# Two-layer attention and convolution network on eight cores: the large attention on 64x64 tiles of TensorE

### Which function is being tuned?

```python
# layer 0: attention over 4096 positions against 1024 pooled keys, plus x
beta = softmax(einsum('bcs,bct->bst', theta(x), maxpool(phi(x))), axis=-1)
x = gamma * w_o @ einsum('bct,bst->bcs', maxpool(g(x)), beta) + x
# layer 1
def pam(x, ...):                      # the large attention: L = 4096 queries, 4096 keys, 8 channels
    q = einsum('oc,ncl->nlo', wq, xf) + bq
    k = einsum('oc,ncl->nol', wk, xf) + bk[:, None]
    attn = softmax(einsum('nlo,nom->nlm', q, k), axis=-1)
    v = einsum('oc,ncl->nol', wv, xf) + bv[:, None]
    return gamma * einsum('ncm,nlm->ncl', v, attn) + x
p = bn_relu(conv3x3(x, w_pam1)); p = pam(p, ...);  p = bn_relu(conv3x3(p, w_pam2))
c = bn_relu(conv3x3(x, w_cam1)); c = cam(c, ...);  c = bn_relu(conv3x3(c, w_cam2))
out = w_out @ (p + c) + b_out
```

### What does the change do?

Keys of even blocks of 512 lie on partitions 0 to 63 and of odd blocks on 64 to 127; queries lie on both halves. All matmuls of the large attention that read keys or probabilities use 64 rows and, but for the first chunk's units, 64 columns. A pair of score tiles takes one key tile of each half. The weighing splits the 128 keys of a tile into row halves, which accumulate in two banks (`acc[:, 0]` and `acc[:, 1]`); ScalarE copies one, VectorE adds them, and the even and odd tiles are added by a mix of two products. Seven copies of the channels are left, and the first 8 rows of each half hold the row of maxima, which TensorE makes on both halves in `work[:, 0]` and ScalarE copies twice. The ring of units has two banks where it had three, and the ones' sums go into it too. The token strings are new. The exponentials wait for `duo_ready` where they waited for `quad_ready`. The first chunk's units come in pairs, and the next image is loaded in four parts.

```diff
-UNIT_TAPS = (9, 12, 15)
+UNIT_TAPS = (6, 11, 15)
-PE_STEP1 = ("u0 s0 u1 p u0 s1 u1 s2 u0 u1 s3 w0 u0 u1 S w1 u0 s4 T u1 s5 u0 w2 A u1 u0 w3 u2 s6 s7 u1 u0 u2 w4 w5 "
-             "u1 s8 u0 s9 u2 w6 u0 s10 u1 u2 s11 w7 u0 m1 u2 w8 w9 u0 u2 s12 u1 s13 u0 w10 w11 u1 s14 u0 u2 s15 "
-             "w12 w13 r1 w14")
-ACT_STEP1 = "r e0 k e1 e2 e3 e4 e5 e6 e7 e8 e9 e10 e11 y e12 e13 e14 e15"
-DVE_STEP1 = "u u u u k u u u u u n0 u n1 u n2 u u c n3 u u u u u u u u u u u u y u u u u u u u f"
+PE_STEP1 = ("u0 u1 s0 p s1 s2 w0 u0 u1 s3 w1 u1 S0 u1 s4 w2 u1 T u1 s5 w3 A0 u0 u1 s6 w4 u0 u1 s7 w5 u0 u1 s8 w6 "
+             "u0 u1 s9 w7 m1 u0 u0 s10 w8 u0 u0 s11 w9 u1 u0 u1 s12 w10 u0 u1 u0 s13 w11 u1 u0 u1 s14 w12 u0 u1 u0 "
+             "s15 w13 r w14")
+ACT_STEP1 = "r e0 k e1 e2 e3 e4 e5 e6 e7 e8 e9 y e10 e11 e12 e13 e14 e15"
+DVE_STEP1 = "u u k u u u u u n0 u n1 c u n2 u u n3 u u u u u u u y u u u u u u u u u u u u u u f"
...
+        def key_block(kc):
+            h = C * (kc % 2)
+            return keys1[h:h + C, chunk(kc // 2)]
+
+        def pair_tiles(q):
+            i, j = q % QT, q // QT
+            return 2 * j * QT + i, (2 * j + 1) * QT + i
...
@@ split_queries (GpSimd) @@
-                nc.gpsimd.tensor_tensor(q1[C:P, chunk(c)], rest[C:P, c % 2, :], second[C:P, c % 2, :],
-                                        ALU.subtract).then_inc(queries_split, 1)
+                for h in (0, C):
+                    last = nc.gpsimd.tensor_tensor(q1[h:h + C, chunk(c)], rest[C:P, c % 2, :], second[C:P, c % 2, :],
+                                                   ALU.subtract)
+                last.then_inc(queries_split, 1)
...
@@ max_unit (TensorE) @@
-                halves(bank, q1[:, c * CHUNK + lt * P:c * CHUNK + (lt + 1) * P],
-                       keys1[:, kc * CHUNK:(kc + 1) * CHUNK]).then_inc(smax_ready, 1)
+                halves(bank, query_tile(c, lt, kc), key_block(kc)).then_inc(smax_ready, 1)
...
@@ mix @@
-                    last = mm(mix_bank(c)[0:C, :], proj_p[:, :], pc[:, chunk(c - 1)])
+                    mm(mix_bank(c)[0:C, :], proj_p[:, :], pc[:, chunk(c - 1)], stop=False)
+                    last = mm(mix_bank(c)[0:C, :], proj_v[:, :], normed[:, :], start=False)
...
@@ score_pair @@
-                        last = halves(work[:, t % 4, :], keys1[:, t * P:(t + 1) * P], q1[:, chunk(c)])
+                        h, own = C * (t % 2), pair_tiles(q)[t % 2] % QT
+                        last = halves(work[:, t % 4, :], key_block(pair_tiles(q)[t % 2] // QT)[:, own * P:(own + 1) * P],
+                                      q1[h:h + C, chunk(c)])
...
@@ weigh_pair @@
-                    h = C * (t % 2)
-                    w, bank = (gt[:, t, :], par) if layer == 0 else (pt_ct[:, t, 0:C], 0)
-                    last = mm(acc[h:h + C, bank, :], w, probs[:, t % 8, :], start=(q == 0),
-                              stop=(q == PAIRS[layer] - 1))
+                    o = C * (t % 2)
+                    if layer == 0:
+                        last = mm(acc[o:o + C, par, :], gt[:, t, :], probs[:, t % 8, :], start=first, stop=final)
+                    else:
+                        for h in (0, 1):
+                            r = slice(C * h, C * h + C)
+                            last = mm(acc[o:o + C, h, :], pt_ct[r, pair_tiles(q)[t % 2], 0:C], probs[r, t % 8, :],
+                                      start=first, stop=final)
...
@@ row (ScalarE), copy_num, take_num @@
-                    nc.scalar.copy(q1[0:2, chunk(c)], ring[0:2, bank, :]).then_inc(row_in, 1)
+                    for h in (0, C):
+                        last = nc.scalar.copy(q1[h:h + 2, chunk(c)], work[h:h + 2, 0, :])
+                    last.then_inc(row_in, 1)
...
-                nc.scalar.copy(half_num[:, :], acc[C:P, 0, :]).then_inc(num_half, 1)
+                nc.scalar.copy(odd_num, acc[:, 1, :]).then_inc(num_half, 1)
...
-                v.tensor_tensor(wnum[C:P, :], acc[0:C, 0, :], half_num[:, :], ALU.add).then_inc(num_taken, 1)
+                v.tensor_tensor(wnum[:, :], acc[:, 0, :], odd_num, ALU.add).then_inc(num_taken, 1)
...
@@ exponentials @@
-                        act.wait_ge(quad_ready, quad_no(b, c, g) + 1)
+                        act.wait_ge(duo_ready, group_no(b, c, g) + 1)
...
@@ normalise1 (VectorE) @@
-                    v.tensor_tensor(pc[C:P, chunk(c)], wnum[C:P, :], inv[C:P, :], ALU.mult).then_inc(u_ready, 1)
+                    v.tensor_tensor(normed[:, :], wnum[:, :], inv[:, :], ALU.mult).then_inc(u_ready, 1)
```

More of the change, by code:

```diff
@@ L58 @@
 STEPS = 2 * NCH
-POOL_QUADS = (NCH - 1) * GROUPS + GROUPS // 2
+POOL_GROUPS = (NCH - 1) * GROUPS + GROUPS // 2
+QUADS = GROUPS - len(DUO_GROUPS)
+EVEN_QUADS = sum(g not in DUO_GROUPS for g in range(0, GROUPS, 2))
+POOL_QUADS = (NCH - 1) * QUADS + EVEN_QUADS
+DVE_QUADS = QUADS - EVEN_QUADS
 AHEAD = 5
@@ L136, in plan_ring1 @@
     return plan
-RING1 = plan_ring1()
+RINGS1 = [plan_ring1(first) for first in (False, True)]
+FIRST_VISITS = {2: (((0, 0), (1, 0)), ((2, 0), (3, 0)))}
+FIRST_VISITS.update({c: (((0, c - 2), (2, c - 3)), ((1, c - 2), (3, c - 3))) for c in range(4, NCH)})
+FIRST_VISITS[3] = (((0, 1), (1, 1)),)
+FIRST_VISITS[4] = (((0, 2), (2, 1)), ((1, 2), (3, 1)))
+FIRST_VISITS[NCH - 1] += (((2, NCH - 3), (3, NCH - 3)),)
+FIRST_LATE = tuple((lt, kc) for kc in (NCH - 2, NCH - 1) for lt in range(QT))
+FIRST_ORDER = tuple(u for c in range(2, NCH) for visit in FIRST_VISITS[c] for u in visit) + FIRST_LATE
 CAM_EXP = 2
-CAM_UNITS = (0, 1, 2, 3, 7, 8)
+CAM_UNITS = (0, 1, 2, 3, 5, 6)
 (BN1_G, BN1_B, BN1_M, BN1_V, BN2_G, BN2_B, BN2_M, BN2_V, B_QK, B_V, B_OUT, GAMMA0, GAMMA_PA, GAMMA_CA,
@@ L325, in pair_no, with group_no @@
             return b * PAIRS_ALL + c * PAIRS[layer] + (layer * NCH * PAIRS[0] + q)
+        def group_no(b, c, g):
+            return b * POOL_GROUPS + c * GROUPS + (g if c < NCH - 1 else (g + 1) // 2)
         def quad_no(b, c, g):
-            return b * POOL_QUADS + c * GROUPS + (g if c < NCH - 1 else (g + 1) // 2)
+            some = range(0, g, 1 if c < NCH - 1 else 2)
+            return b * POOL_QUADS + c * QUADS + sum(i not in DUO_GROUPS for i in some)
         def step_no(b, layer, c):
@@ L651, in weigh_pair @@
                     pe.wait_ge(num_taken, b * NCH + (c + 1))
+                first, final = q == 0, q == PAIRS[layer] - 1
                 for t in (2 * q, 2 * q + 1):
-                    h = C * (t % 2)
-                    w, bank = (gt[:, t, :], par) if layer == 0 else (pt_ct[:, t, 0:C], 0)
-                    last = mm(acc[h:h + C, bank, :], w, probs[:, t % 8, :], start=(q == 0),
-                              stop=(q == PAIRS[layer] - 1))
+                    o = C * (t % 2)
[6 more added lines that the diff above has]
+                                      start=first, stop=final)
                 last.then_inc(probs_used, 1)
             def sum_quads(b, c):
[L662 to L672, removed]
+                whole = c < NCH - 1
+                pe.wait_ge(duo_ready, group_no(b, c, GROUPS - 1 if whole else GROUPS - 2) + 1 + 2)
+                pe.wait_ge(quad_ready, quad_no(b, c, GROUPS))
+                if not whole:
+                    pe.wait_ge(odd_duo_ready, (b + 1) * (GROUPS // 2))
+                    pe.wait_ge(odd_quad_ready, (b + 1) * DVE_QUADS)
+                for g in range(SLOTS):
                     j = 32 * (g % 4)
-                    last = mm(acc[j:j + 32, 1, :], ones[:, :], quads[:, g, :], start=(g < 4), stop=(g >= 4))
+                    last = mm(sum_bank(c)[j:j + 32, :], ones[:, :], quads[:, g, :], start=(g < 4), stop=(g >= SLOTS - 4))
                 last.then_inc(ones_done, 1)
@@ L680, in total @@
                 pe.wait_ge(sum_taken, b * NCH + c + 1)
-                mm(acc[C:P, 1, 0:CHUNK // 32], fold_sums[:, :], inv_t[:, 0:CHUNK:32]).then_inc(total_ready, 1)
+                for h in (0, C):
+                    last = mm(sum_bank(c)[h:h + C, 0:CHUNK // 32], fold_sums[:, :], inv_t[:, 0:CHUNK:32])
+                last.then_inc(total_ready, 1)
             def attend0(b, c):
@@ L712, in ring_free @@
                 def ring_free(user):
[L714 to L724, removed]
+                    had = RINGS1[not before][user][1]
+                    if had == "sum":
+                        pe.wait_ge(total_taken, b * NCH + c)
+                    elif had == "attn":
+                        pe.wait_ge(cam_w_ready, b + 1)
                     elif had == "mix":
                         pe.wait_ge(mix_split, mix_no(b, c) + 1)
-                    elif nxt:
+                    elif had is not None and nxt:
                         pe.wait_ge(max_done, tile_no(b, 1, c + 1, had + 1 + 2))
@@ L769, in attend1 @@
                         pe.wait_ge(attn_ready, b + 1)
[L770 removed]
+                        ring_free("attn")
+                        mm(ring_bank(c, "attn")[:, 0:C], attn[:, :, :].rearrange("c a d -> c (a d)"), idn[0:C, 0:C])\
                             .then_inc(attn_t_ready, 1)
```

(86 more changed lines are left out.)

128 lines of the change are left out of this document (71 added, 57 removed).

### What did one profiled run look like?

One profiled execution on the slowest core, in us unless ns is written; L12 is line 12 of the kernel. 1 busy time (PEld: TensorE's weight loads), 2 busy tenths in 40 slices (PEclk: granted clock), 3 DMA queues, 4 the chain that ended last, 5 costly groups with the idle time before them and its releaser, 6 DMA issues.

```text
span 978.2 us, 12808 instructions; the slowest of 8 cores (974.3 to 978.2 us)
## 1 busy us (share of the span) xinstructions
PE 886.3 (91%) x4908; PEld 419.7 (43%) x4916; DVE 683.0 (70%) x1088; ACT 496.7 (51%) x616; POOL 548.0 (56%) x330
## 2 busy tenths in 40 slices
PE   5999999798899889879989989989899899889897
PEld 2443465343334334324654436554333334333364
DVE  8689367878777777745677865678777777775543
ACT  6466522355455455445646663235455546445532
POOL 8523411589889888853211233119889888887500
PEclk9799999899999999999999999989999999999999
DMA  4000100000000000000000000000000000000001
GB/s 102 1 0 1 44 1 1 1 1 1 1 2 1 1 1 1 2 1 0 17 16 12 0 1 1 1 1 1 1 1 1 1 1 1 1 2 1 1 11 33
DMA packets 3196, 6.45 MB, mean 7 GB/s; under 512 B 1152, under 2 KB 1408, under 8 KB 3072
## 3 DMA queue, kind: packets, MB, share of 16 engines
q1 hardware_dynamic: 2912, 5.60, 2.6%
q10 hardware_dynamic: 224, 0.04, 0.0%
HBM read 3.54 MB, written 2.10 MB: 6 GB/s over the span
## 4 chain that ended last, share of the span: by engine, by line
PE 64%; DVE 28%; ACT 3%; issue 3%; POOL 1%; DMA 0%; another core or an unknown queue 0%; ACTq 0%
PE acc L539 30%; PE work L539 20%; PE ring L539 13%; DVE mx L1301 10%; DVE mx L1346 3%; DVE pc L1391 2%; DVE keys L1594 2%; DVE mx_cols L1316 1%; ACT coarse L1004 1%; ACT probs L1078 1%; DVE y_pad L1408 1%; DVE c_pad L1412 1%; DVE inv L1364 1%; DVE upper_lower L1374 1%; PE acc L847 1%
## 5 line engine op out<-in xcount | busy, mean ns | idle before, releaser
L1078 ACT ACTIVATE probs<-work 128x1024 f32<-128x1024 f32 x320 | 316.2, 1022 | 273.6 <-PE work L539 254.9
L1301 DVE TENSOR_REDUCE mx<-ring 128x1 f32<-128x512 f32 x414 | 272.8, 687 | 106.3 <-PE ring L539 100.6
L481 POOL TENSOR_TENSOR duos<-probs 128x1024 f32<-128x1024 f32 x120 | 282.6, 2355 | 79.6 <-ACT probs L1078 51.9
L539 PE MATMUL acc<-probs,pt_ct 128*64 128x512 f32 x1024 | 260.8, 598 | 3.7 <-ACT probs L1078 2.1
L539 PE MATMUL ring<-keys,qall 128*64 128x512 bf16 (+1 forms) x756 | 168.0, 390 | 14.3 <-DVE mx L1301 7.2
L488 POOL TENSOR_TENSOR quads<-duos 128x512 f32<-128x512 f32 x120 | 158.2, 1318 | 37.4 <-PE acc L539 29.0
L539 PE MATMUL work<-qall,keys 128*64 128x512 bf16 x1024 | 160.9, 387 | 0.0
L539 PEld LDWEIGHTS acc<-probs,pt_ct 128*64 128x64 f32 x1024 | 76.1, 137 | 80.1 <-issue 52.3
L539 PEld LDWEIGHTS ring<-keys,qall 128*64 128x64 bf16 (+1 forms) x764 | 54.1, 109 | 117.0 <-DVE mx L1301 66.5
L539 PEld LDWEIGHTS work<-qall,keys 128*64 128x64 bf16 x1024 | 69.1, 112 | 70.8 <-issue 40.4
L539 PE MATMUL work<-y_pad,w 128*128 128x512 f32 x288 | 89.1, 449 | 2.2 <-DVE y_pad L1399 2.2
(11 more groups left out here) (146 smaller groups left out, 912.0 us busy)
## 6 DMA issues: line engine op xcount, KB each, us to landing
out<-quads SPq DMA_DIRECT2D x16, 128.0 KB, 2.4
x_in<-in_x SPq DMA_DIRECT2D x4, 256.0 KB, 5.2
x_in<-in_x SPq DMA_DIRECT2D x1, 1024.0 KB, 8.7
pc<-in_w_c SPq DMA_DIRECT2D x1, 576.0 KB, 6.0
pc<-in_w_c2p SPq DMA_DIRECT2D x1, 288.0 KB, 6.3
pc<-in_w_c2c SPq DMA_DIRECT2D x1, 288.0 KB, 7.3
idn<-in_ident SPq DMA_DIRECT2D x1, 64.0 KB, 5.8
wi<-in_w_in ACTq DMA_DIRECT2D x1, 32.0 KB, 4.1
```

The source lines that it names most:

```text
L481: nc.gpsimd.tensor_tensor(duos[:, :, :], probs[:, slot:slot + 2, :], probs[:, slot + 2:slot + 4, :], ALU.add).then_inc(duo_ready, 1)
L539: return nc.tensor.matmul(o, a, r, start=start, stop=stop)
L1078: nc.scalar.activation(probs[:, s % 8:s % 8 + 2, :], work[:, s % 4:s % 4 + 2, :], ACT.Exp).then_inc(exp_done, 1)
L1301: v.tensor_reduce(mx[:, par, lt, kc:kc + 1], ring[:, bank, :] if isinstance(bank, int) else bank, AX.X, ALU.max).then_inc(max_done, 1)
```

### How fast was the old version?

| | |
|---|---|
| time, median of 3 runs | 980.03 us (979.94 to 982.13) |
| profiled execution, its own time | 980.04 us |
| span in its profile | 978.2 us |
| spans of the 8 cores | 974.3 to 978.2 us |
| busy in the span | PE 886.3 us (91%), DVE 683.0 us (70%), POOL 548.0 us (56%), ACT 496.7 us (51%) |
| PE matmuls, weight loads | 4908, 4916 |
| chain that ended last | PE 64%, DVE 28%, ACT 3%, issue 3%, POOL 1% |
| granted TensorE clock, mean of the slowest core | 0.977 |

### Faster or slower?

The kernel now needs 6.5% more time.

The kernel after the change took 1044.92 us (median of 4 runs) against 980.37 us before: ratio 1.0652, 95% interval 1.0631 to 1.0673. It is 6.5% slower; the forecast was 938 us.

What follows compares the result with a forecast made beforehand. With TensorE relieved, it took GpSimd (30.7 us a step) and VectorE, close behind, as the limits and expected 32.2 us per step. Full steps, last steps and first units: 980 - 35 - 5 - 2 = 938 us, between 915 and 966.

Steps and rivals of the forecast that it cites:

- the four score matmuls of a pair would run together: Large attention of layer 1, TensorE: score matmuls of a pair overlap on quadrants, saving about 3.4 us per step.
- the float32 weighing on four quadrants: TensorE, large attention: twice the matmuls at half the rows, four at a time, so no change from 13.8 us per step.
- The strongest way to the other side: Weighing not four at once, or tile changes draining; weighing half as long again costs 110 us, about 1048 us; slower: 0.09.
- I expect 32.2 us per step: One full step of layer 1's large attention: 2.5 us less than 34.7, or 35 us over 14 full steps.
- eight groups on GpSimd at 3.84 us: GpSimd, each step: groups start every 3.84 us when it never waits, making 30.7 us, close to VectorE's load.
- the units now have two banks instead of three: Ring of units in the large attention: named beside the 32.2 us step, with no size of its own.
- 2.3 from units: TensorE's max units in a step: only neighbours in its order overlap on quadrants, saving about 2.3 us.
- 0.9 for a second mix product: TensorE, each step: the extra product of the mix adds 0.9 us.
- TensorE at about 26 us of work: TensorE per step: falls from about 31 us of work to about 26, so it stops being the limit.
- draining at such changes: TensorE: every change between quadrants and full rows (ones, totals, mix) drains the array; part of the slower case, chance 0.09.
- The last step of an image: Large attention, the two last steps, which have no units: about 2.5 us given back each, 5 us in all.
- The first units beside the convolution: First units of each image, paired on row halves: about 1 to 2 us saved per image.

### Why was the prediction wrong?

The prediction was 938 us, faster by 42; the kernel took 1044.9 us, slower by 64.5.

**What it said of the array was right.** It said that the four score matmuls of a pair would run together, and that the float32 weighing on four quadrants would cost no more than before. In the chain of waits a pair of scores went from 0.43 to 0.22 us and a weighed pair stayed at 0.86 us. The strongest way to the other side that it named, a weighing half as long again, did not happen; that the 1048 us it gave for this lie near the measured time is chance. The slower time came another way.

**The step that failed: "I expect 32.2 us per step".** It took the busiest engine's work, eight groups on GpSimd at 3.84 us, added a little, and called that the step. A full step took 38.9 us, against 34.7 before. The work fits into 32 us (GpSimd, the busiest but TensorE, is busy 29.3 us of the step, before and after), the waits between engines do not. The prediction did note that the units now have two banks instead of three, and gave this no price of its own; in the token order of before it cost 3.9 us a step.

**The main cause is the ring of two banks together with the token order laid over it.** Weighing on row halves fills both numerator banks, so the bank that the units, quad sums and channel attention used is gone. TensorE takes its matmuls in the order of the tokens: a unit whose bank is not free holds up the scores and the weighing behind it, and VectorE then waits for the next unit until these are done. In the trace this is a loop of 2.34 us (maximum 0.70, unit 0.40, scores 0.22, weighing 0.86, next unit 0.09, and gaps) in which VectorE works only 1.89 us. In a step VectorE waited 12.7 us for units, against 7.5 before. Put into the kernel before without a single quadrant, the two banks and the order (with the row of maxima in the scores' bank) made it 1070.3 us from 980.1: more than the whole loss. On those 128x64 tiles the loop was 2.70 us long.

**How the two parts share.** The two banks alone, in the order of before, gave 1038.2 us (+58). The order alone, with three banks, gave 1035.5 us (+55), but there the last subtraction for the row of maxima ran into a GpSimd addition and took 2.1 us, 1.8 of the 3.7 us that a step lost and some 21 us in all, and in five of its full steps the granted clock was 0.96. The kernel after the change has neither (0.18 us; a clock of 1.00 in all full steps but the first of each image). At a clock of 1.00 the steps are 34.7 us with three banks and the old order, 38.7 with two banks, 38.4 with the new order, 41.4 with both. So the bank is worth 3.9 us a step in the old order, and in the new one 3.0, or 4.8 if that subtraction is counted out; the order as such is worth about 1.9 with three banks and 2.7 with two. The bank is the larger part. Without the slow subtractions the two parts add up, 58 and 34 us against the 90 of both. What a better order for two banks could win back was not tried.

**What the quadrants earned.** The prediction had 3.4 us a step from scores and 2.3 from units, less 0.9 for a second mix product: 4.8, and TensorE at about 26 us of work. Its busy time in a step fell from 32.1 to 29.3 us. From the two-bank kernel on 128x64 tiles to the kernel after the change a step went from 41.4 to 38.9 us, and the time from 1070.3 to 1044.9: 2.5 us a step, 25.4 us in all, rest of the change included. The time taken from TensorE counts where the chain runs through it: in the loop 0.36 us per turn.

**Why weighing was put on quadrants too, and whether it need be.** With the weighing alone back on full rows the kernel took 1097.5 us, 52.6 more: each change from 64x64 to 128x64 tiles and back lengthened the loop by 0.41 us (2.34 to 2.75). The prediction had named draining at such changes, but only for the ones, totals and mix, which stayed on full rows; of these the chain shows the units and quad sums in a row, 2.59 us after the change and 2.47 in the same order without quadrants. The Trainium skill, "TensorEngine Tiling (Array Packing)", Key Properties, says that a change of tiling mode drains the array; the trace agrees in that the pair of changes costs 0.41 us, though no run tells draining from lost overlap between neighbouring matmuls. Giving the freed bank to the ring then won back 43.0 us (1054.5 us) and the old order a further 41.9 (1012.6 us; part of this last gain is again the slow subtraction, 1.68 us with the new order and 0.18 with the old). That is still 32.5 us slower than before, but at a clock of 1.00 its step is only 0.6 to 0.9 us longer (35.3 to 35.6 us); nine of its fourteen full steps were granted 0.95 and mostly took 36.9 us. Why the clock was lower there stays open. The Trainium skill, "TensorEngine Tiling (Array Packing)", PSUM Bottleneck, says that tiling speeds up TensorE but not the emptying of PSUM; the 685 ns of a maximum, 687 before, agree.

**The smaller terms.** The last step of an image was to give 2.5 us and gave 1.3. The first units beside the convolution, in pairs, were to save 1 to 2 us an image; the stretch from the last row of the small attention to the first row of the large one grew in image 0 from 80.6 to 83.0 us. GpSimd was busy 30.3 us in it where it had been 19.7, mostly with the second query subtraction, but whether that lengthened it was not tested; the rest of the 64.0 us (6.1 us outside the full steps) is in these stretches.

### What carries over to other kernels?

Before a layout is changed to unload TensorE, count the PSUM banks that it takes from the buffers between engines, and price them by following one turn of the loop: with two banks, an in-order engine and a consumer at 0.69 us per bank, all that stands between two units in the order is part of the loop. A bound from the busiest engine's work (30.7 us here) is a floor and no forecast when the kernel before already stands 4 us above it. Where matmuls of different tile sizes would alternate, count each round trip as a cost (0.41 us here). And when two changes of one stage are tried apart, look for a short operation that meets a long one in only one of the runs: here such a meeting made 21 of 55 us and hid that the two effects add up.

### What did the runs show of the hardware?

- Four matmuls on the four 64x64 quadrants run together in bf16 and in float32: 0.22 us for four of 512 bf16 columns, 0.86 us for four of 512 float32 columns (eight records). On 128x64 tiles four of bf16 took 0.43 us and two of float32 0.86.
- Alternating 64x64 bf16 scores and 128x64 float32 weighing lengthened a loop from 2.34 to 2.75 us, 0.41 us per round trip, at a granted clock of 1.00.
- A VectorE subtraction of 128x4 elements from SBUF took 0.18 us while GpSimd was idle and 2.10 us when it began during a GpSimd addition of 2.34 us, and it ended as the addition did. The Trainium skill, "SBUF — State Buffer", section "SBUF: two separate sides", says that VectorE and GpSimd share a port pair as an exclusive lock: of a VectorE operation with two SBUF inputs and a GpSimd operation that reads SBUF, the one that starts first has it for its whole length and the other waits; the trace agrees. The subtraction sat at the border of a step, where the next step's scores wait for it.
- The granted clock differed between kernels with the same matmul work. In the kernel before with the order of after and three banks, steps with TensorE busy 33.8 of 39.9 us had 0.96 and others, busy 32.1 of 38.4 us, had 1.00; the kernel before, busy 32.1 of 34.7 us, had 1.00. With scores and units on quadrants, weighing on full rows and three banks, most steps had 0.92 to 0.96. What decides between them stays open.
